# Asking for the rows of two expert tiles from SyncE instead of GpSimd

## The chip, the cores and the metric

The kernel runs on one core of a Trainium2 chip. The metric is the device time of one execution in microseconds (us). Five engines work side by side, each through its own program in order, and meet at semaphores: TensorE (matmuls and transposes), VectorE, ScalarE, GpSimd and SyncE. SyncE here computes nothing: it asks for DMA transfers and waits. GpSimd computes a little and asks for the transfers whose rows are picked by an index.

## The reference

A cross-attention stage over 16 sequences of 112 tokens (width 256) is followed by a four-layer transformer. Each layer is

```
h = rms(x, ln1_w[l]);  x = clip(x + attention(h, wq[l], wk[l], wv[l], wo[l]), -100, 100)
h = rms(x, ln2_w[l])
logits = h @ wr[l]                      # 8 experts, the best two of each token
for e in range(8):
    out += comb[..., e] * ((silu(h @ wg[e]) * (h @ wu[e])) @ wd[e])   # 256 -> 512 -> 256
x = clip(x + out, -100, 100)
```

The change touches the way in which tokens reach their experts in these four layers; everything is float32.

## The kernel before

A layer has an attention stage, which goes through 16 sequences, and an expert stage, which goes through 35 tiles (`NT`) of 128 token rows (`SLOT`), each tile for one expert. Between the two stages the tokens are sorted by expert: GpSimd scatters each token's row (256 values and four more) twice into a buffer `sorted_x` in device memory, by positions that VectorE has worked out. The scatters come in two parts: those of the first 9 sequences (`scattered[0]`) go out during the attention stage, and tiles 0 to 7 (`WHOLE` is 8) need only them. Those of the last 7 sequences (`scattered[1]`, 14 transfers) go out when the expert stage has begun, and tiles from 8 on need both parts.

A tile T goes through these steps. The rows are loaded from `sorted_x` into one of two buffers `xe[u]`, u being T's parity. TensorE turns them with two transposes (`turn_tile`, L899), ScalarE copies the result to `xeT[u]` (`copy_tile`, L1282) and VectorE copies two columns of the rows (`copy_factors`, L1808), after which `xe[u]` is free (semaphore `m_r`). TensorE multiplies with the expert's gate and up weights (`up`, L905, eight matmuls), ScalarE and VectorE make the hidden block of it (L1292, L1814, L1816), the block is turned, and TensorE multiplies it with the down weights (`down`, L931). The result is stored (`store_tile`, L415).

How the hidden block is turned depends on the tile. Up to tile 5 (`EARLY` is 6) TensorE does it, and the down projection of a tile comes one tile later. From tile 6 on VectorE rearranges 32 x 32 blocks (`blocks`, L1824), SyncE stores them in four transfers (`store_hidden`, L425) and, when these have landed, loads them back in the order that the down projection wants (`load_hidden`, L437); the down projection then comes two tiles later. So there is one tile, number 7, behind whose matmuls no down projection stands. In a tile TensorE's order is: gate matmuls, up matmuls, the transposes of the next tile, the down projection of an earlier tile. VectorE's order is: the hidden block of T (`hidden`), `copy_factors` of T + 1, `blocks` of T, the copy of an earlier result.

SyncE's program for the expert stage is `layer_io`. It goes in pairs of tiles (`pair`): in each tile it asks for the rows of the tile two further on, stores the hidden block, stores a result, and asks for the hidden block. For the pair of tiles 6 and 7 it leaves out the rows (`load=False`): those of tiles 8 and 9 are asked for by GpSimd at the end of `move_rows`, behind its last scatter, with semaphores of their own (`ld_late`). After that GpSimd arranges the next layer's attention weights (`arrange_weights`, L551 and L554) and then waits until enough expert tiles are stored (`ahead`, L563). From the pair of tiles 8 and 9 on, SyncE's program is a loop.

Of the kernel before, what the change touches and what calls it, by code (L numbers as in the profile page):

```python
# [13 lines left out]
B, S, D = 16, 112, 256  # L14
# [4 lines left out]
FF, E, TOPK = 512, 8, 2  # L19
# [8 lines left out]
SLOT = 128  # L28
DECS = 5
PARTS = ((0, 9), (9, 16))  # L30
# [3 lines left out]
WHOLE = -(-(PARTS[0][1] * S * TOPK - E * (SLOT - 1)) // SLOT)  # L34
NT = B * S * TOPK // SLOT + E - 1
TILES = ((NT + 1) // 2, NT // 2)
# [75 lines left out]
def xattn_ffn(nc, x, ctx_1024, w_sim, b_sim, W_qv, b_qv, ln1_w, ln2_w, wq, wk, wv, wo, wr, wg, wu, wd, const, out):  # L112
    with ExitStack() as stack:
        def sb(name, shape, dt=F32):
            return stack.enter_context(nc.sbuf_tensor(name, shape, dt))

        def sem(name):
            return stack.enter_context(nc.semaphore(name))
# [4 lines left out]
        sorted_x = nc.dram_tensor("sorted_x", [HROWS, DX], F32, kind="Internal").ap()  # L123
# [53 lines left out]
        xe = [sb(f"xe{u}", [128, DX])[:, :] for u in range(2)]  # L177
# [83 lines left out]
        ld_xe = [sem(f"ld_xe{i}") for i in range(2)]  # L261
        st_ye = [sem(f"st_ye{i}") for i in range(2)]
        st_hid = [sem(f"st_hid{i}") for i in range(2)]
        ld_hid = [sem(f"ld_hid{i}") for i in range(2)]
        ld_late = [sem(f"ld_late{i}") for i in range(2)]
        st_res, st_zero, st_out, ld_res = sem("st_res"), sem("st_zero"), sem("st_out"), sem("ld_res")
        gathered = [sem(f"gathered{i}") for i in range(2)]
        late = [sem(f"late{b}") for b in range(PARTS[0][1], B)]
        scattered = [sem(f"scattered{i}") for i in range(2)]
# [18 lines left out]
        m_r, m_h, m_y, m_z = (sem(n) for n in ("m_r", "m_h", "m_y", "m_z"))  # L288
# [16 lines left out]
        def alone(engine):  # L305

            engine.sem_inc(passed, 1)
# [11 lines left out]
        def _(sp):  # L319
# [76 lines left out]
            def layer_io(l, last):  # L396
# [9 lines left out]
                def load_tile(T, u, peeled=False):  # L406
                    if not peeled:

                        sp.wait_ge(m_r, l * NT + T - 1)
                        alone(sp)  # L410
                    sp.dma_start(xe[u], sorted_x[bass.ds((NT - 1) * SLOT - T * SLOT, SLOT), :]).then_inc(ld_xe[u], 16)

                def store_tile(T, u):
                    sp.wait_ge(m_y, l * NT + T + 1)
                    sp.dma_start(sorted_y[bass.ds(T * SLOT, SLOT), :], ye[u]).then_inc(st_ye[u], 16)  # L415

                def store_hidden(T, u, n):

                    sp.wait_ge(m_z, l * 2 * HID + T - EARLY + 1)
                    alone(sp)  # L420
                    if not (isinstance(T, int) and T < EARLY + 2):
                        sp.wait_ge(ld_hid[u], l * HID * 16 + n * 16)
                        alone(sp)
                    for r in range(4):
                        sp.dma_start(hid_d[u][:, :, r, :].rearrange("h (c i) x -> i (h c) x", c=4),  # L425
                                      hidB[u][32 * r:32 * r + 32, :].rearrange("i (g x) -> i g x", g=8)).then_inc(st_hid[u], 16)

                def load_hidden(T, u, n):

                    sp.wait_ge(st_hid[u], l * HID * 64 + n * 64 + 64)  # L430
                    alone(sp)
                    if isinstance(T, int) and T < EARLY + 2:
                        sp.wait_ge(m_dn, l * NT + EARLY)
                    else:
                        sp.wait_ge(m_dn, l * NT + T - 1)
                    alone(sp)
                    sp.dma_start(hidG[u].rearrange("p (h x) -> p h x", h=2),  # L437
                                  hid_d[u].rearrange("h p r x -> p h (r x)")).then_inc(ld_hid[u], 16)
# [6 lines left out]
                def between(piece):  # L445

                    if piece == 0:
                        sp.wait_ge(p_wo, (l + 1) * B)
                    if last:
                        gs = slice(GB * piece, GB * piece + GB)  # L450
                        sp.dma_start(res_l[:, gs, :], res_d[:, gs, :]).then_inc(ld_res, 16)
                    else:
                        out_weights(l + 1, piece)
# [9 lines left out]
                def pair(i, first=False, pieces=False, load=True, blocks=False):  # L463
                    for u in range(2):
                        if load:
                            load_tile(i * 2 + u + 2, u)
                        if pieces:
                            between(i * 2 + u)
                        if blocks:
                            store_hidden(i * 2 + u, u, i - EARLY // 2)  # L470
                        if not first:
                            store_tile(i * 2 + u - 2, u)
                        if blocks:
                            load_hidden(i * 2 + u, u, i - EARLY // 2)

                pair(0, first=True, pieces=True)
                pair(1, pieces=True)
                for i in range(2, WHOLE // 2 - 1):
# [18 lines left out]
            for l in range(L):  # L497
                layer_io(l, l == L - 1)
# [4 lines left out]
        def _(pool):  # L503
# [115 lines left out]
            def scatter_first(l, a, z):  # L619

                if a == 0:
                    pool.wait_ge(d_pos, l * 2 + 1)
                    alone(pool)
                for b in range(a, z):
                    scatter(0, b)

            def move_rows(l):

                scatter_first(l, SOONER[1], PARTS[0][1])
                out_factors(l, 1)  # L630
                pool.wait_ge(d_pos, l * 2 + 2)
                alone(pool)
                for b in range(*PARTS[1]):
                    scatter(1, b)
                pool.wait_ge(scattered[1], (l + 1) * 16 * (B - PARTS[0][1]) * TOPK)
                for u in range(2):
                    pool.wait_ge(m_r, l * NT + WHOLE + u - 1)
                    row = (NT - 1 - WHOLE - u) * SLOT
                    pool.dma_start(xe[u], sorted_x[row:row + SLOT, :]).then_inc(ld_late[u], 16)

            def ahead(l):

# [11 lines left out]
            for i in range(-4, B + 4):  # L654
# [16 lines left out]
                if ZERO_FROM <= i < B:  # L671
                    n = i - ZERO_FROM
# [14 lines left out]
            for b in range(PARTS[0][1], B):  # L687
                i = b - PARTS[0][1]
# [6 lines left out]
        def _(pe):  # L695
# [129 lines left out]
            def layer(l, last_layer):  # L825
# [62 lines left out]
                wr_l = wr_s[:, bass.ds(l, 1), :, :].rearrange("p a k e -> p (a k) e")  # L888

                def turn_tile(T, u, n, bank=5):  # L890
                    if isinstance(T, int) and WHOLE <= T < WHOLE + 2:
                        pe.wait_ge(ld_late[u], (l + 1) * 16)
                    else:
                        late_one = 0 if isinstance(T, int) and T < WHOLE else 1
                        pe.wait_ge(ld_xe[u], (l * (TILES[u] - 1) - late_one) * 16 + n * 16)
                    if not (isinstance(T, int) and T < 2):
                        pe.wait_ge(m_xT, l * NT + T)
                    for k in range(KD):
                        last = pe.transpose(ps[:, bank, k * SLOT:k * SLOT + SLOT],  # L899
                                            xe[u][:, 0:D].rearrange("p (m k) -> p k m", k=KD)[:, k], ident)  # L900
                    last.then_inc(m_tx, 1)
# [1096 lines left out]
```

## Time and profile before

| | before |
|---|---|
| runs | 1915.98 us median of 3 (1915.91 to 1919.41) |
| the profiled execution | 1918.16 us, of it 1916.3 us between first and last instruction (span) |
| TensorE matmuls busy | 1843.1 us, 96% of the span |
| VectorE, ScalarE, GpSimd busy | 66%, 50%, 28% |
| mean granted TensorE clock | 0.992 |
| rows of tiles, asked by SyncE | 132 transfers of 130.0 KB, 2.4 us to landing (median) |
| rows of tiles, asked by GpSimd | 8 transfers of 130.0 KB, 2.8 us to landing (median) |

The profile is of one execution. Busy times leave out waits and the issuing of DMAs. A row of a timeline gives the start, the duration, the engine (SPq is SyncE's queue of requests), the line of the kernel, what is written and read, and how many instructions were merged; in brackets stands how long the engine had been idle and what ended that. The duration of a DMA request is the time for which the engine is held by it; the transfer lands later.

### The profile page before, as it was taken

To read this page: it belongs to the slowest core of one execution; us is meant where nothing else is said; L and a number is where in the kernel's file an instruction comes from. 1 tells how busy PE (TensorE), PEld (TensorE's weight loads), DVE (VectorE), ACT (ScalarE), POOL (GpSimd) and SP (SyncE) were. 2 spreads that over 40 slices of the span, in tenths; PEclk is the share of its full clock that TensorE was granted. 3 is DMA by queue.
4 is the path that set the end of the run, shared out by engine and by line. 5 is a ranking of instruction groups with operands and counts; after the bars stand their busy time and mean duration, and the time that the engine had idled before them with its cause. 6 is when DMAs were issued, how large, how long until landed. Compare 5 with 4: busy or idle time off the path is not lost.

```text
span 1916.3 us, 36427 instructions
## 1 busy us (share of the span) xinstructions
PE 1843.1 (96%) x10640; PEld 1361.8 (71%) x10641; DVE 1256.4 (66%) x3013; ACT 953.1 (50%) x3629; POOL 538.8 (28%) x712
## 2 busy tenths in 40 slices
PE   6999999999999999999999999999999999999993
PEld 4788888766668888765667888765667888765662
DVE  3676768654467878754467788754466788754465
ACT  4546776632226776732225777632225777642220
POOL 3652212440032332430032233431032332520023
PEclk9999999999999999999999999999999999999997
DMA  6322220245662330236562430236663330135664
GB/s 163 111 88 105 100 100 2 84 106 146 146 156 86 136 114 6 84 95 147 146 161 80 134 127 6 84 82 146 148 159 90 115 129 29 51 89 139 148 175 133
DMA packets 244412, 208.17 MB, mean 109 GB/s; under 512 B 136995, under 2 KB 215541, under 8 KB 244149
## 3 DMA queue, kind: packets, MB, share of 16 engines
q1 hardware_dynamic: 229928, 170.54, 32.5%
q0 software_dynamic: 13952, 35.33, 6.3%
q8 instruction: 82, 1.34, 0.3%
q14 instruction: 70, 0.57, 0.1%
q10 hardware_dynamic: 380, 0.38, 0.1%
HBM read 135.23 MB, written 70.95 MB: 108 GB/s over the span
## 4 chain that ended last, share of the span: by engine, by line
PE 69%; DVE 10%; ACT 9%; POOL 4%; issue 4%; DMA 2%; SPq 2%; POOLq 0%; DVEq 0%; ACTq 0%
PE ps L905 23%; PE ps L931 12%; ACT parena L1243 8%; PE ps L791 7%; PE ps L871 6%; PE ps L847 3%; PE ps L821 3%; PE ps L836 3%; PE ps L799 2%; DVE rope L1566 2%; POOL qk L584 2%; PE ps L773 2%; DVE rmax L1586 2%; DVE rope L1570 2%; PE ps L899 2%
## 5 line engine op out<-in xcount | busy, mean ns | idle before, releaser
L905 PE MATMUL ps<-arena,xeT 128*128 x1120 | 511.0, 593 | 3.6 <-ACT xeT L1282 3.6
L1243 ACT ACTIVATE parena<-ps,nmax 112x112 f32<-112x112 f32 x1024 | 345.4, 388 | 112.6 <-DVE nmax L1587 112.6
L905 PEld LDWEIGHTS ps<-arena,xeT 128*128 128x128 f32 x1120 | 209.7, 190 | 193.7 <-issue 187.5
L584 POOL TENSOR_TENSOR qk<-qk,rope 128x448 f32<-128x448 f32 x128 | 146.2, 1143 | 551.6 <-DVE rope L1570 551.4
L1292 ACT ACTIVATE parena<-ps,er 128x512 f32<-128x512 f32 x140 | 96.2, 687 | 375.5 <-PE ps L905 371.9
L791 PE MATMUL ps<-xnT,wqk_s 128*128 128x224 f32 x1280 | 273.6, 357 | 0.0
L563 POOL DMA_INDIRECT y_in<-sorted_y,pos x114 | 111.3, 977 | 486.5 <-DMA sorted_y<-tarena 383.4
L1243 ACT ACTIVATION_READ_ACCUMULATOR parena<-ps,nmax 112x1 f32 x1024 | 247.2, 241 | 0.0
L871 PE MATMUL ps<-wo_s,oT 128*112 128x256 f32 x1024 | 237.9, 385 | 1.3 <-issue 1.3
L791 PEld LDWEIGHTS ps<-xnT,wqk_s 128*128 128x128 f32 x1280 | 233.5, 191 | 3.4 <-ACT parena L1243 0.4
L1814 DVE SCALAR_TENSOR_TENSOR parena<-parena,ps 128x512 f32<-128x512 f32 x140 | 96.2, 687 | 193.9 <-ACT parena L1292 193.9
L871 PEld LDWEIGHTS ps<-wo_s,oT 128*112 128x112 f32 x1024 | 175.7, 177 | 43.0 <-issue 2.0
L1586 DVE TENSOR_REDUCE rmax<-ps 112x8 f32<-112x896 f32 x128 | 139.0, 1086 | 57.3 <-PE ps L821 57.0
L1282 ACT ACTIVATE xeT<-ps,ln2T 128x128 f32<-128x128 f32 x280 | 87.4, 364 | 175.1 <-PE ps L899 173.6
L931 PE MATMUL ps<-arena,tarena 128*128 x672 | 160.1, 381 | 1.4 <-ACT tarena L1298 0.8
L614 POOL DMA_INDIRECT sorted_x<-x_sb,pos_x x128 | 126.0, 984 | 108.1 <-DVE pos_x L1745 72.7
L1252 ACT ACTIVATE tarena<-ps 112x448 f32<-112x448 f32 x256 | 130.4, 585 | 33.9 <-PE ps L836 33.2
L1816 DVE SCALAR_TENSOR_TENSOR parena<-parena,er,ps 128x512 f32<-128x512 f32 x140 | 104.6, 747 | 59.4 <-PE ps L905 58.9
L1596 DVE TENSOR_TENSOR parena<-parena,rrec 112x896 f32<-112x896 f32 x128 | 139.8, 1092 | 4.6 <-DVE rrec L1595 0.2
L931 PEld LDWEIGHTS ps<-arena,tarena 128*128 128x128 f32 x672 | 124.8, 195 | 13.9 <-issue 2.2
L1256 ACT ACTIVATE oT<-ps 128x448 f32<-128x448 f32 x128 | 69.7, 545 | 126.3 <-PE ps L847 126.1
L836 PE MATMUL ps<-cst,parena 112*112 112x112 f32 x1024 | 119.7, 259 | 5.3 <-DVE parena L1596 4.0
(187 smaller groups left out, 2751.8 us busy)
## 6 DMA issues: line engine op xcount, KB each, us to landing
sorted_y<-tarena SPq DMA_DIRECT2D x140, 128.0 KB
xe<-sorted_x SPq DMA_DIRECT2D x132, 130.0 KB, 2.4
arena<-in_L_ffn_wg_dram SPq DMA_DIRECT2D x32, 512.0 KB, 3.6
arena<-in_L_ffn_wu_dram SPq DMA_DIRECT2D x32, 512.0 KB, 4.5
arena<-in_L_ffn_wd_dram SPq DMA_DIRECT2D x32, 512.0 KB, 5.6
hid_d<-tarena SPq DMA_DIRECT2D x224, 64.0 KB
tarena<-hid_d SPq DMA_DIRECT2D x56, 256.0 KB, 2.7
hid_d<-parena SPq DMA_DIRECT2D x224, 64.0 KB
```

Source lines behind the costliest of these rows:

```text
L563: pool.indirect_dma_start(out=y_in[:, b % 2, k, :], out_offset=None, in_=sorted_y[0:FIRST * SLOT, :] if b < PARTS[0][1] else sorted_y, in_ ...
L584: pool.tensor_tensor(q, q, rope[m % 2][:, :], ALU.add).then_inc(g_rope, 1)
L614: pool.indirect_dma_start(out=sorted_x if h == 0 else sorted_x[0:HROWS - WHOLE * SLOT, :], out_offset=bass.IndirectOffsetOnAxis(ap=pos_x[: ...
L791: last = pe.matmul(ps[:, bank, x * TN:x * TN + TN], wqk_s[:, k, n, :], xnT[:, g % 2, k, :], start=(k == 0), stop=(k == KD - 1))
L836: last = pe.transpose(ps[0:S, 4 + j, i * S:i * S + S], prob[:, p * 8 + j * 4 + i, :], ident[0:S, 0:S])
L871: last = pe.matmul(ps[0:S, 6, 0:D], oT[:, p, i * S:i * S + S], wo_s[:, 4 * p + i, :], start=(p == 0 and i == 0), stop=(p == 1 and i == 3))
L905: last = pe.matmul(ps[:, bank, :], xeT[u][:, k, :], w[:, bass.ds(e * 1024 + k * 512, 512)], start=(k == 0), stop=(k == KD - 1))
L931: last = pe.matmul(ps[:, 6, u * D:u * D + D], chunk, wd_s[:, bass.ds(e * 1024 + c * D, D)], start=(c == 0), stop=(c == 3))
L1243: last = act.activation(prob[:, n, :], ps[0:S, bank, h * S:h * S + S], ACT.Exp, bias=nmax[:, b % 2, n:n + 1], scale=SCALE, accum_out=rsum[ ...
L1252: act.activation(probT[:, unit, :], ps[0:S, 4 + unit % 2, 0:GN], ACT.Copy).then_inc(a_pt, 1)
L1586: step(dve.tensor_reduce(rmax[:, hs].rearrange("p (n h) -> p n h", n=2), heads(b, p), AX_X, ALU.max))
L1596: dve.tensor_tensor(prob[:, hs, :], prob[:, hs, :], bc(rrec[:, hs], 2, [S, 8, S]), ALU.mult).then_inc(d_norm, 1)
```

## The change

SyncE asks for the rows of tiles 8 and 9 where it left them out before, at the end of each half of that pair, behind the request for the hidden block of tile 6 or 7; ahead of tile 8's it waits for the second part of the scatters. GpSimd's two requests with their waits go, and so do the two semaphores; TensorE then counts all row loads of a parity on one semaphore.

```diff
@@ layer_io, pair(i, first=False, pieces=False, load=True, blocks=False)
                         if blocks:
                             load_hidden(i * 2 + u, u, i - EARLY // 2)
+                        if not load:
+                            if u == 0:
+                                sp.wait_ge(scattered[1], (l + 1) * 16 * (B - PARTS[0][1]) * TOPK)
+                            load_tile(i * 2 + u + 2, u)
@@ move_rows
                 for b in range(*PARTS[1]):
                     scatter(1, b)
-                pool.wait_ge(scattered[1], (l + 1) * 16 * (B - PARTS[0][1]) * TOPK)
-                for u in range(2):
-                    pool.wait_ge(m_r, l * NT + WHOLE + u - 1)
-                    row = (NT - 1 - WHOLE - u) * SLOT
-                    pool.dma_start(xe[u], sorted_x[row:row + SLOT, :]).then_inc(ld_late[u], 16)
@@ turn_tile
-                    if isinstance(T, int) and WHOLE <= T < WHOLE + 2:
-                        pe.wait_ge(ld_late[u], (l + 1) * 16)
-                    else:
-                        late_one = 0 if isinstance(T, int) and T < WHOLE else 1
-                        pe.wait_ge(ld_xe[u], (l * (TILES[u] - 1) - late_one) * 16 + n * 16)
+                    pe.wait_ge(ld_xe[u], l * 16 * TILES[u] + n * 16)
```

## Rows read from the trace of the kernel before

**Rows 1.** Page, parts 1 and 4: busy engines, and the chain that ended last.

```profile
PE 1843.1 (96%) x10640; PEld 1361.8 (71%) x10641; DVE 1256.4 (66%) x3013; ACT 953.1 (50%) x3629; POOL 538.8 (28%) x712
...
PE 69%; DVE 10%; ACT 9%; POOL 4%; issue 4%; DMA 2%; SPq 2%; POOLq 0%; DVEq 0%; ACTq 0%
```

**Rows 2.** Waits, 96 us on and all: waiter, releaser: us in total, times, longest.

```profile
PE ps L836 <- DVE parena L1596: 4.0, 4, 1.0
...
PE ps L899 <- DMA xe<-sorted_x: 1.7, 5, 0.7
...
POOL y_in L563 <- DMA sorted_y<-tarena: 383.4, 4, 100.2
```

**Rows 3.** Timeline, first layer, tiles 6 to 9: start us, us, engine, line.

```profile
423.71 1.83 SPq L425 DMA_DIRECT2D hid_d<-tarena  x4
423.81 3.60 PE L905 MATMUL ps<-arena,xeT 128*128 x8
...
425.31 1.18 POOL L639 DMA_DIRECT2D xe<-sorted_x  x2 [2.29 <-DMA sorted_x<-x_sb,pos_x]
...
427.11 0.38 SPq L437 DMA_DIRECT2D tarena<-hid_d  x1
...
428.07 0.51 PE L899 MATMUL ps<-cst,xe 128*128 128x128 f32 x2 [0.67 <-DMA xe<-sorted_x]
...
428.72 0.70 DVE L1824 STREAM_TRANSPOSE parena<-parena 128x512 f32<-128x512 f32 x1
...
429.47 3.69 PE L905 MATMUL ps<-arena,xeT 128*128 x8 [0.89 <-ACT xeT L1282]
429.51 1.83 SPq L425 DMA_DIRECT2D hid_d<-parena  x4
...
432.89 0.38 SPq L437 DMA_DIRECT2D oT<-hid_d  x1
433.00 0.39 PE L899 MATMUL ps<-cst,xe 128*128 128x128 f32 x2
...
433.88 0.37 SPq L411 DMA_DIRECT2D xe<-sorted_x  x1
```

**Rows 4.** Timeline, second and fourth layer, the same place.

```profile
860.04 1.18 POOL L639 DMA_DIRECT2D xe<-sorted_x  x2 [1.91 <-DMA sorted_x<-x_sb,pos_x]
...
862.15 0.38 SPq L437 DMA_DIRECT2D tarena<-hid_d  x1
...
862.66 0.51 PE L899 MATMUL ps<-cst,xe 128*128 128x128 f32 x2 [0.26 <-DMA xe<-sorted_x]
...
1733.05 0.38 SPq L437 DMA_DIRECT2D tarena<-hid_d  x1
...
1733.54 0.51 PE L899 MATMUL ps<-cst,xe 128*128 128x128 f32 x2 [0.28 <-DMA xe<-sorted_x]
```

**Rows 5.** Timeline, fourth layer, tile 10's rows: asked for by SyncE, and first use.

```profile
1741.17 0.36 SPq L411 DMA_DIRECT2D xe<-sorted_x  x1
...
1743.70 0.37 PEld L899 LDWEIGHTS ps<-cst,xe 128*128 128x128 f32 x2 [0.50 <-DMA xe<-sorted_x]
```

**Rows 6.** One line's instructions: landing of SyncE's loads (L411), then GpSimd's (L639).

```profile
DMA to landing us min/median/max: 1.9/2.4/4.5
...
DMA to landing us min/median/max: 2.5/2.8/3.6
```

**Rows 7.** Timeline of TensorE in the start-up, around a wait for a transfer.

```profile
37.32 1.46 PE L773 MATMUL ps<-arena 128*112 128x256 f32 x6
...
40.81 1.09 PE L702 MATMUL ps<-cst,arena 125*128 125x125 f32 x6 [1.38 <-DMA arena<-in_ctx_dram]
...
42.06 2.77 PE L773 MATMUL ps<-arena 128*112 128x256 f32 x6
```

**Rows 8.** Windows: us, busy of five engines, granted clock, DMA share, GB/s.

```profile
42.06:44.62 2.56, 2.56 (x8) 1.90 (x7) 0.59 (x2) 1.10 (x3) 0.14 (x1) 0.50 1.01 217
...
428.00:433.00 5.00, 4.04 (x10) 1.95 (x11) 1.76 (x4) 1.31 (x3) 3.74 (x18) 1.00 0.66 149
```

More of the change, by code:

```diff
@@ L264, in xattn_ffn @@
         ld_hid = [sem(f"ld_hid{i}") for i in range(2)]
-        ld_late = [sem(f"ld_late{i}") for i in range(2)]
         st_res, st_zero, st_out, ld_res = sem("st_res"), sem("st_zero"), sem("st_out"), sem("ld_res")
```

## The prediction

> **What bounds the kernel now.** I read the busy shares first, then the chain of work that ended last: TensorE is busy for 96% of the span and carries 69% of the chain [rows 1]. A change that delays no matmul costs nothing, and a delay of a matmul in the expert stage moves everything behind it. The table of waits comes next, for where TensorE still waits once the start-up is over: no group is larger than 4.0 us in all (1.0 us a time), and for rows of expert tiles (L899) it waits 1.7 us in five places. GpSimd's largest wait is for stored expert tiles, four times, 383.4 us in all [rows 2]: its next duty after the rows of tiles 8 and 9 has some 100 us of room in each layer.
>
> Then the timeline of the first layer around tiles 6 to 9 [rows 3], whose four parts the change sets against each other:
> - GpSimd asks for tiles 8 and 9 at 425.31, as soon as the last scatters have landed. TensorE ends tile 7's gate and up matmuls at 427.41 (423.81 + 3.60), waits 0.67 us for tile 8's rows and turns them from 428.07 on. Tile 7 is the one tile with no down projection behind it, so 0.89 us pass until ScalarE's copy lets tile 8's first matmul start at 429.47; no change of loads touches this second gap.
> - SyncE meanwhile asks for the four stores of tile 6's hidden block (423.71 to 425.54), waits for them to land, and asks for the block's return at 427.11.
> - VectorE rearranges tile 7's hidden block at 428.72, after it has copied two columns of tile 8's rows: in its program that copy stands first. So SyncE's stores for tile 7 (429.51) come behind tile 8's rows.
> - SyncE asks for tile 7's block at 432.89, and for tile 10's rows at 433.88.
>
> **The change part by part.** It removes two row loads per layer from GpSimd's queue (8 in all) and puts them into SyncE's, each behind the request for the hidden block of tile 6 or 7. SyncE executes in order, so the two requests take their place behind its waits for the hidden stores to land. The bytes, the buffers and TensorE's order of work stay.
>
> *The wait for the scatters on SyncE.* They had landed by 425.31, and SyncE comes to the wait after 427.49 (427.11 + 0.38). In the second layer GpSimd's requests start at 860.04, SyncE's for the hidden block at 862.15 [rows 3, 4]. The wait is over some 2 us before it is reached and costs only its instruction. Behind it stand the load of tile 10 and the stores for tile 8. Tile 10 is turned a down projection and eight matmuls (3.6 us alone) after tile 9, and its load is now the next request behind tile 9's, so it is in time.
>
> *Tile 8.* From the start of the request for tile 6's block I add 0.38 for that request, 0.10 for the two waits, and 2.50 from the request for rows to the first transpose. The 0.10 is an estimate between 0 and 0.61, the gap from 433.27 to 433.88 at the loop's entry, which has register work that this unrolled place lacks [rows 3]. The 2.50 follows a load of SyncE behind a hidden block: asked at 1741.17, used at 1743.70, 2.53 us [rows 5]; all 132 loads of SyncE land in 1.9 to 4.5 us, median 2.4, GpSimd's in 2.5 to 3.6, median 2.8 [rows 6]. The new request stands closer behind the 256 KB of the hidden block than those in the loop, which is worth up to 0.3 us (to GpSimd's median); I take nothing for it. Tile 8's transposes then start at 430.09 instead of 428.07 (2.02 later), at 865.13 instead of 862.66 (2.47) and at 1736.03 instead of 1733.54 (2.49); the third layer is taken like its neighbours (2.48). Sum: 9.5 us [rows 3, 4].
>
> *Tile 9.* Count from the start of tile 8's transposes. The stores for tile 7's block start 1.44 us later (429.51 against 428.07), the block is asked for 3.38 us after that, and 0.38 + 0.10 + 2.50 bring tile 9's rows: 7.80 us. TensorE is ready for them at 4.93 (433.00). It waits 2.87 us per layer, where it waits for nothing now: 11.5 us. A turn that starts from a wait takes 0.51 instead of 0.39 us [rows 3]: 0.5 us more. The down projection of tile 6 stands behind the transposes of tile 9, so it is not available as cover, and what comes after is as dense as now.
>
> *The clock.* Tile 8's wait becomes 2.68 us (427.41 to 430.09), with the 0.89 behind it. The start-up shows what such a gap can do: after a wait of 1.38 us six matmuls take 2.77 us, where the same six took 1.46 before it [rows 7], and the granted clock in that stretch is 0.50, the 1.2 GHz level; the present gaps of 0.67 and 0.89 us leave the clock at 1.00, the 2.4 GHz level [rows 8]. So I expect the clock to fall at tile 8. A doubled stretch there costs 1.3 us (2.77 less 1.46) and falls on tile 8's own matmuls, which have 2.87 us to spare before tile 9's rows arrive. What gets through is the slower turn of tile 8, about 0.2 us per layer (half of 0.39), 0.8 us in all; the bounds are 0 and 5.2 us, four times 1.3, if the clock falls again at tile 9, where nothing waits behind. I take 0.8, since the fall at tile 8 fills part of tile 9's gap and leaves about 1.6 us of it. The Trainium skill (TensorE: Matmul & The Clock Gate, section HAM oscillation) has it that a loop in which TensorE waits for a DMA at each tile is throttled in the wait and begins each tile cold; by that the upper bound would be due, a sum of 26.7 us. The trace has no second gap so soon behind a slow stretch that could settle it.
>
> *GpSimd.* It loses a wait of 2.29 us and two requests of 1.18 us together, and begins the arranging of the next layer's weights some 3.5 us earlier, which ends in the wait of about 100 us named above. I count it at nothing; the gain is bounded by nothing that waits for it.
>
> **Sum.** 9.5 + 11.5 + 0.5 + 0.8 = 22.3 us on the profiled execution, 1918.16 us: 1940.5 us, its span from 1916.3 to 1938.6. That execution is 2.2 us above the median of the timed runs, 1915.98, within which the same waits stand; the median becomes 1938.3 us. Lower ends: a landing 0.5 us shorter in eight places (4.0), no time for the waits (0.8) and no clock fall (0.8) leave 16.7 us. Upper ends: the loop's 0.61 in eight places (4.1), 0.3 us each for the crowded queue (2.4) and the clock's 5.2 (4.4 more) make 33 us.
>
> **Rivals.**
> *A second clock fall (slower still).* The clock falls at tile 9 too, each time before 5.5 us of dense work (down projection of tile 6 and tile 9's matmuls). For it: the 1.38 us gap was enough once. Against it: the whole of the present 1.56 us at tile 8 was not. 22.3 + 4.4 = 26.7: 1942.7 us.
>
> *Only tile 8 pays.* If tile 7's block were rearranged before tile 8's rows are touched, SyncE would be through with it in time and tile 9's term would go: 9.5 + 0.8 = 10.3, 1926.3 us. Against it stands the order on VectorE, where the rearranging starts 0.65 us behind the first transpose (428.72 against 428.07), and in the code. It would need SyncE's second round to be 2.87 us shorter.
>
> *SyncE's request is the quicker one (not slower).* SyncE's loads land in 2.4 us where GpSimd's take 2.8, so if SyncE reached the request when the scatters land, tile 8's wait would shrink by 0.4 us a layer, at most by the 1.7 us of waits that there are: 1914.4 us. This decides only if SyncE asks before 425.57 (428.07 less 2.50); it sits in its wait for tile 6's stores until 427.1, 1.5 us too late, and nothing in the change shortens that wait. The Trainium skill (DMA: Bandwidth & Descriptors, section Issuing engine by pattern) gives simple loads to Sync and calls its path generally faster; by that rule alone the edit is a gain. The landing medians bear out the rule, and the order in SyncE's queue overrules it.
>
> *The delay is given back.* If some later point of the layer waited for work that began before tile 8, the delay would vanish in it: about 1916 us. It needs 5 us of TensorE waits per layer to vanish in; the largest group has 1.0 us per layer, and GpSimd's gathers wait for the stored tiles, which move along.
>
> **How the numbers follow.** Forecast (two stalls, the clock's cost mostly hidden) 0.60, with its own range 1934 to 1942 us; second clock fall 0.22; only tile 8 0.09; given back 0.04; quicker request 0.03; anything faster than these 0.02. Changes within 0.2% (3.8 us) can't be told from none here: same takes the given-back and the quicker case, 0.07; faster 0.02; slower 0.91. The range 1932 to 1946 us leaves out the cases near 1926 and below (0.18) and little above.
>
> **What will show it.** In the changed profile GpSimd's 8 loads are gone and SyncE has 140. Each layer has two waits of TensorE at L899's place for rows, 2.4 to 2.8 us before tile 8 and up to 2.9 before tile 9, less where the clock has stretched tile 8; TensorE's waits on these loads sum to some 18 to 23 us. Tile 8's request stands about 0.5 us behind the one for tile 6's block, and no wait on SyncE ends with a scatter. The granted clock drops in the 10 us from tile 8's rows on. All stretches behind tile 9 keep their length. I am wrong if the two waits are there but the span grows by less than 16 us (then something behind gives time back), if tile 9 waits for nothing, or if the waits are longer than 3.5 us (then the loads land late behind the hidden block).

## The result, and the profile after

| | before, run beside it | after |
|---|---|---|
| median of the runs | 1918.26 us (8 runs, 1915.91 to 1922.82) | 1946.73 us (7 runs, 1939.9 to 1950.36) |
| ratio | | 1.0142, 95% interval 1.0124 to 1.0159 |
| profiled execution, its span | 1918.16, 1916.3 us | 1944.04, 1942.2 us |
| mean granted clock | 0.992 | 0.988 |

The change makes the kernel slower by 1.4%, 27 us by the ratio (0.0142 x 1918.26) and 25.9 us by the two profiled spans. The forecast was 22.3 us. On the median that the prediction started from, the ratio gives 1915.98 x 1.0142 = 1943.2 us, inside its range; the plain median of 1946.73 stands 0.7 us above the range's upper end, beside runs of the kernel before that were 2.3 us higher as well. The prediction's own upper ends add up to 33 us (1949 us), so its range of 1932 to 1946 us was drawn tighter than its terms allow.

The page's parts 1 and 4 of the changed kernel, for [rows 1]: busy engines, and the chain that ended last.

```profile
PE 1857.2 (96%) x10640; PEld 1367.4 (70%) x10641; DVE 1256.9 (65%) x3013; ACT 953.4 (49%) x3629; POOL 535.2 (28%) x704
...
PE 73%; DVE 9%; ACT 8%; issue 3%; DMA 3%; POOL 3%; SPq 1%; POOLq 0%; DVEq 0%; ACTq 0%
```

TensorE shows the same 96%: the busy share hides the loss, because 14.1 us of the 25.9 are counted as busy (1857.2 less 1843.1). They are the same 10640 matmuls, some of them at a lower clock.

The waits of the changed kernel, for [rows 2] (waiter, releaser: us in total, times, longest):

```profile
PE ps L893 <- DMA xe<-sorted_x: 15.6, 9, 2.9
...
POOL y_in L566 <- DMA sorted_y<-tarena: 422.7, 4, 109.2
```

TensorE's waits for rows (the turn is now L893, gate and up L899, down L925) went from 1.7 to 15.6 us, and GpSimd's long wait for stored tiles only grew.

The timeline of the first layer, the same place as [rows 3] (SyncE's stores are now L424, the hidden block L436, the rows L410):

```profile
424.39 3.60 PE L899 MATMUL ps<-arena,xeT 128*128 x8
...
427.73 0.38 SPq L436 DMA_DIRECT2D tarena<-hid_d  x1
...
428.23 0.39 SPq L410 DMA_DIRECT2D xe<-sorted_x  x1
...
430.90 0.50 PE L893 MATMUL ps<-cst,xe 128*128 128x128 f32 x2 [2.91 <-DMA xe<-sorted_x]
...
431.52 0.70 DVE L1818 STREAM_TRANSPOSE parena<-parena 128x512 f32<-128x512 f32 x1
...
432.29 5.39 PE L899 MATMUL ps<-arena,xeT 128*128 x8 [0.89 <-ACT xeT L1276]
432.31 1.82 SPq L424 DMA_DIRECT2D hid_d<-parena  x4
...
435.69 0.38 SPq L436 DMA_DIRECT2D oT<-hid_d  x1
...
436.19 1.37 SPq L410 DMA_DIRECT2D xe<-sorted_x  x2
...
438.80 0.51 PE L893 MATMUL ps<-cst,xe 128*128 128x128 f32 x2 [1.11 <-DMA xe<-sorted_x]
...
439.75 3.53 PE L925 MATMUL ps<-arena,tarena 128*128 x8 [0.45 <-issue]
...
446.70 0.39 PE L893 MATMUL ps<-cst,xe 128*128 128x128 f32 x2
```

Read it as a relay. SyncE asks for tile 6's block at 427.73 and for tile 8's rows 0.50 us later; TensorE, ready at 427.99, turns them at 430.90. Only then comes VectorE's rearranging (431.52), then the stores (432.31), the block (435.69), tile 9's rows and tile 10's in one breath (436.19), and TensorE's turn of tile 9 at 438.80. Tile 8's own matmuls take 5.39 us instead of 3.69, and the down projection behind tile 9 takes 3.53 instead of 1.90.

The granted clock of these stretches in the changed kernel, for [rows 8] (window, its length, busy time of five engines, granted clock, DMA share, GB/s):

```profile
424.00:431.00 7.00, 4.09 (x12) 1.78 (x11) 2.07 (x4) 0.69 (x1) 4.85 (x23) 1.00 0.53 130
431.00:436.00 5.00, 4.11 (x8) 1.89 (x9) 0.84 (x3) 1.31 (x3) 0.00 (x0) 0.72 0.40 79
436.00:440.00 4.00, 2.44 (x7) 0.93 (x6) 2.03 (x4) 0.57 (x2) 0.00 (x0) 0.92 0.49 132
440.00:446.00 6.00, 6.00 (x15) 3.82 (x15) 0.68 (x3) 0.74 (x2) 0.00 (x0) 0.72 0.37 70
```

The two windows at 0.72 hold a stretch at each level: from 433.3 to 436.4 us the granted clock is 0.50, the 1.2 GHz level, and from 439.8 to 442.6 it is 0.54. So the clock fell twice in this layer, once behind each wait. At tile 8 it fell not in the wait but behind it: the turn at 430.90 still took 0.50 us, and the clock was 1.00 until 433.2. Taken from the same timelines, the distances between TensorE's first instructions in all four layers:

| us from | before | after |
|---|---|---|
| tile 7's first matmul to tile 8's turn | 4.26, 3.86, 3.76, 3.87 | 6.51, 6.40, 6.47, 6.32 |
| tile 8's turn to tile 9's | 4.93 in each | 7.90, 8.12, 7.90, 8.15 |
| tile 9's turn to tile 10's | 5.39, 5.39, 5.39, 5.40 | 7.90, 6.17, 6.16, 6.30 |

The differences sum to 9.95, 12.35 and 4.96 us: 27.3 us, against 25.9 us between the spans. The whole loss sits in these three steps of each layer; what is left over, 1.4 us of the other sign, is spread over the rest of the layers.

### The profile page after: what moved, and what is told of

Same layout as the page of the kernel before. It is cut to its first block, busy times and chain, and to the rows that moved or that the text cites. A ratio compares the mean times of both kernels' runs of the same rounds, so it can differ in the third digit from the quotient of the medians.

```text
span 1942.2 us, 36431 instructions
## 1 busy us (share of the span) xinstructions
PE 1857.2 (96%) x10640; PEld 1367.4 (70%) x10641; DVE 1256.9 (65%) x3013; ACT 953.4 (49%) x3629; POOL 535.2 (28%) x704
## 4 chain that ended last, share of the span: by engine, by line
PE 73%; DVE 9%; ACT 8%; issue 3%; DMA 3%; POOL 3%; SPq 1%; POOLq 0%; DVEq 0%; ACTq 0%
PE ps L899 23%; PE ps L925 12%; ACT parena L1237 8%; PE ps L789 7%; PE ps L869 6%; PE ps L845 4%; PE ps L819 3%; PE ps L834 3%; PE ps L797 2%; PE ps L771 2%; DVE rope L1560 2%; POOL qk L587 2%; PE ps L893 2%; DVE rmax L1580 2%; DVE rope L1564 2%
## 5 line engine op out<-in xcount | busy, mean ns | idle before, releaser
L899 PE MATMUL ps<-arena,xeT 128*128 x1120 | 519.1, 601 | 3.6 <-ACT xeT L1276 3.6
L899 PEld LDWEIGHTS ps<-arena,xeT 128*128 128x128 f32 x1120 | 212.9, 193 | 198.8 <-issue 192.5
L925 PE MATMUL ps<-arena,tarena 128*128 x672 | 162.1, 384 | 3.0 <-issue 2.1
L925 PEld LDWEIGHTS ps<-arena,tarena 128*128 128x128 f32 x672 | 125.6, 196 | 16.8 <-issue 4.7
```

The source lines that it names most:

```text
L899: last = pe.matmul(ps[:, bank, :], xeT[u][:, k, :], w[:, bass.ds(e * 1024 + k * 512, 512)], start=(k == 0), stop=(k == KD - 1))
L925: last = pe.matmul(ps[:, 6, u * D:u * D + D], chunk, wd_s[:, bass.ds(e * 1024 + c * D, D)], start=(c == 0), stop=(c == 3))
```

## The experiments

The theory after the result: the loss is the place in SyncE's queue, the relay makes two waits of it, and the slow clock is mostly hidden in the second one. Its rivals: SyncE as the asking engine, crowding of its DMA queue, the clock itself, GpSimd's earlier release.

### Does the place cost, or the engine that asks?

Both requests stand at the head of the pair, ahead of tile 6's stores (no other line differs from the changed kernel):

```diff
                         if load:
                             load_tile(i * 2 + u + 2, u)
+                        elif u == 0:
+                            sp.wait_ge(scattered[1], (l + 1) * 16 * (B - PARTS[0][1]) * TOPK)
+                            load_tile(i * 2 + 2, 0)
+                            load_tile(i * 2 + 3, 1)
...
-                        if not load:
-                            if u == 0:
-                                sp.wait_ge(scattered[1], (l + 1) * 16 * (B - PARTS[0][1]) * TOPK)
-                            load_tile(i * 2 + u + 2, u)
```

> SyncE waits for the scatters and asks for both tiles' rows at the head of the pair, ahead of tile 6's stores. If only the place costs, the rows come when GpSimd's came or 0.2 us sooner (2.5 against 2.76 us from request to turn), tile 9 waits for nothing, the stores of tile 6 start about 2.5 us later and the block still lands before its down projection: 0 to 1.5 us below the kernel before, no difference that can be told. Rival one, SyncE as the asking engine costs by itself: 10 us or more above. Rival two, the late stores of tile 6 are paid at its down projection: 1 to 2 us per layer, 4 to 8 us above.

Measured: 1921.47 us (12 runs) against 1920.36 for the kernel before, ratio 1.0009, interval 1.0000 to 1.0018. The timeline of this kernel's first layer, with the request, the turn of tile 8 and that of tile 9:

```profile
425.07 0.80 SPq L410 DMA_DIRECT2D xe<-sorted_x  x2
...
427.15 0.51 PE L893 MATMUL ps<-cst,xe 128*128 128x128 f32 x2 [0.19 <-DMA xe<-sorted_x]
...
432.08 0.39 PE L893 MATMUL ps<-cst,xe 128*128 128x128 f32 x2
```

From request to turn it takes 2.08 us here, less than GpSimd's 2.76 in [rows 3], and tile 9 follows by 4.93 us, as before. In the other three layers TensorE's matmuls wait for no rows at tile 8. SyncE is the faster asker and the loss is gone: the engine is not the cause, the place is. The Trainium skill (DMA: Bandwidth & Descriptors, section Issuing engine by pattern) has the path of Sync as generally faster than GpSimd's, and the trace agrees: from the request until TensorE takes the rows up, tile 8 needs 2.08 to 2.17 us in the four layers here and 2.55 to 2.76 us in the kernel before. TensorE's waits at tile 8 that were to be gained are too small to show in the time (1.7 us in [rows 2]).

In the next kernel each request stands at the head of its own half, tile 9's behind the request for tile 6's block (the lines at the end of the half go):

```diff
-                        if load:
-                            load_tile(i * 2 + u + 2, u)
+                        if u == 0 and not load:
+                            sp.wait_ge(scattered[1], (l + 1) * 16 * (B - PARTS[0][1]) * TOPK)
+                        load_tile(i * 2 + u + 2, u)
```

> As the kernel with both requests at the head, but tile 9's at the head of its own half, behind the request for tile 6's block and ahead of tile 7's stores. The block of tile 6 is asked for some 0.4 us sooner than there, and tile 9's request comes about 4 us later, which leaves some 0.7 us before TensorE wants it: the same time as with both at the head, within 1 us of the kernel before. Rival: the 0.7 us are used up, and tile 9 waits 0.5 us or more with 0.8 us for the turn from a wait: 5 us above.

Measured: 1919.59 us (12 runs), ratio 0.9991, interval 0.9979 to 1.0003. As expected, the same time as before, but two effects cancel in it. Tile 8 is turned 0.3 to 0.8 us sooner behind tile 7's first matmul than in the kernel before. Tile 10 is turned 5.95, 6.20, 6.15 and 6.30 us after tile 9 instead of 5.39, although TensorE's matmuls wait for tile 9's rows in the last layer alone, 0.06 us. The section on the prediction comes back to this. Neither of the two kernels beats the kernel before by anything that can be told.

Now the requests stand ahead of the request for the hidden block, but behind the stores (the same lines, moved up):

```diff
+                        if not load:
+                            if u == 0:
+                                sp.wait_ge(scattered[1], (l + 1) * 16 * (B - PARTS[0][1]) * TOPK)
+                            load_tile(i * 2 + u + 2, u)
                         if blocks:
                             load_hidden(i * 2 + u, u, i - EARLY // 2)
```

> The changed kernel, with the requests for rows ahead of the request for the hidden block instead of behind it, so ahead of SyncE's wait for the stores to land, and behind its four stores and the result's store. If the place in SyncE's queue is what costs, the request for tile 8 comes at about 2.3 us behind the first of these stores instead of 3.9, and tile 8 is turned 0.6 to 1.0 us later than in the kernel before (2.5 after the change), tile 9 6.4 us after tile 8 instead of 7.9 (4.93 before): 4 x (0.8 + 1.5 + 0.8) = 12 us above the kernel before, up to 4 us more for the clock. Rival, a load of SyncE's is slow whatever its place: within 4 us of the changed kernel.

Measured: 1928.66 us against 1920.36, ratio 1.0046 (1.0028 to 1.0063), 8.3 us where 12 were expected. In its first layer tile 8 is turned 4.70 us after tile 7's first matmul, and tile 9 6.62 us after tile 8, with no wait for rows at tile 9: tile 8's matmuls at the low clock (5.39 us) set that distance, and tile 10 follows after 5.53. In the other three layers tile 8's matmuls take 3.70 us, tile 9 waits 0.99 to 1.09 us for its rows and is turned 6.08 to 6.17 us after tile 8. So the same two requests cost nothing that can be told at the head, 0.4% behind the stores, and 1.4% behind the wait for these stores to land as well.

### One tile at a time

SyncE asks for tile 8 only; GpSimd asks for tile 9 behind its last scatter, on a semaphore of its own (TensorE's count of the loads, changed to match, is left out here and in the next edit):

```diff
-                        if not load:
-                            if u == 0:
-                                sp.wait_ge(...)
-                            load_tile(i * 2 + u + 2, u)
+                        if not load and u == 0:
+                            sp.wait_ge(...)
+                            load_tile(i * 2 + u + 2, u)
...
+                pool.wait_ge(scattered[1], (l + 1) * 16 * (B - PARTS[0][1]) * TOPK)
+                pool.wait_ge(m_r, l * NT + WHOLE + 1 - 1)
+                row = (NT - 1 - WHOLE - 1) * SLOT
+                pool.dma_start(xe[1], sorted_x[row:row + SLOT, :]).then_inc(ld_late[1], 16)
```

> SyncE asks for tile 8 as after the change, GpSimd for tile 9 behind its last scatter. Tile 8's transposes come 2.5 us later per layer, 9.9 us. If the changed kernel hid the slow clock of tile 8's matmuls (5.2 to 6.5 us instead of 3.7) in tile 9's wait, that wait is gone here and the slow clock shows: 1.5 to 2.8 us more per layer, 16 to 21 us in all, and tile 9 waits for no rows. Rival: the slow clock costs nothing in itself, 10 us.

Measured: 1936.51 us against 1920.63, ratio 1.0077 (1.0056 to 1.0099), 15.9 us. TensorE in its first layer (turn L902, matmuls L908):

```profile
428.81 0.51 PE L902 MATMUL ps<-cst,xe 128*128 128x128 f32 x2 [2.96 <-DMA xe<-sorted_x]
430.20 5.39 PE L908 MATMUL ps<-arena,xeT 128*128 x8 [0.89 <-ACT xeT L1285]
435.43 0.39 PE L902 MATMUL ps<-cst,xe 128*128 128x128 f32 x2
```

Tile 9 waits for nothing, and yet it is turned 6.62 us after tile 8 instead of 4.93: the slow matmuls now stand in the open (5.89, 6.11 and 5.39 us long in the other layers). In this profile tile 8's turn comes 10.3 us later in the four layers together and the slow matmuls add 8.4 us, 1.7 to 2.6 a layer. This execution took 1939.21 us, the longest of the four runs; of the median's 15.9 us some 6 are then left for the clock, if the wait costs 10 in every run. The same slow stretch is in the changed kernel, where it is covered by tile 9's wait.

SyncE asks for tile 9 only, GpSimd for tile 8 (the same edit the other way round):

```diff
+                        if not load and u == 1:
+                            sp.wait_ge(...)
+                            load_tile(i * 2 + u + 2, u)
...
+                pool.wait_ge(scattered[1], (l + 1) * 16 * (B - PARTS[0][1]) * TOPK)
+                pool.wait_ge(m_r, l * NT + WHOLE + 0 - 1)
+                row = (NT - 1 - WHOLE - 0) * SLOT
+                pool.dma_start(xe[0], sorted_x[row:row + SLOT, :]).then_inc(ld_late[0], 16)
```

> GpSimd asks for tile 8 as before the change, SyncE for tile 9 as after it. If the order of SyncE's queue sets tile 9's wait, tile 8 keeps its wait of under 0.7 us and tile 9's transposes start 7.8 us after tile 8's (4.93 before): 4 x 2.9 = 11.6 us, and 4 x 0.77 = 3.1 us for a turn that starts from a wait (what the changed kernel showed behind tile 9), 14.7 us together. With the clock falling in this gap, at full rate before it and with nothing behind to hide it, another 1.5 to 2 us per layer: 21 to 23 us. Rival one, the gap doesn't move the clock: 14.7 us and 1.00 throughout. Rival two, tile 9's wait is only a consequence of tile 8's late rows: under 3 us in all.

Measured: 1948.87 us against 1920.63, ratio 1.014 (1.0118 to 1.0162), 28 us: as much as the whole change, and 5 to 7 us more than the theory allowed. The timeline of the second layer shows where (turn L902, down L934, VectorE's copy of two columns L1811, its rearranging L1827, SyncE's rows L411):

```profile
869.11 0.51 PE L902 MATMUL ps<-cst,xe 128*128 128x128 f32 x2 [0.28 <-DMA xe<-sorted_x]
...
869.65 2.58 DVE L1811 COPY er<-xe 128x2 f32<-128x2 f32 x1
...
872.14 0.70 DVE L1827 STREAM_TRANSPOSE parena<-parena 128x512 f32<-128x512 f32 x1
...
876.81 1.31 SPq L411 DMA_DIRECT2D xe<-sorted_x  x2
...
879.51 0.71 PE L902 MATMUL ps<-cst,xe 128*128 128x128 f32 x2 [5.31 <-DMA xe<-sorted_x]
...
880.41 3.78 PE L934 MATMUL ps<-arena,tarena 128*128 x8 [0.20 <-issue]
```

Two things add up. In the second and third layer the relay starts 2.4 us late, because VectorE's copy of two columns, 0.16 us elsewhere, takes 2.58 us (2.55 in the third); it ends within 0.1 us of the last of GpSimd's copies for the next layer's weights. And the clock falls behind tile 9's wait in all four layers, with nothing behind to hide it: tile 10 is turned 8.62, 8.94, 8.39 and 9.08 us after tile 9, where the changed kernel needs 6.2 without a fall. That is 2.2 to 2.9 us per fall.

The first of the two was put to the test with GpSimd's arranging held back, else the same kernel. The semaphore in the edit counts ScalarE's copies of turned tiles, so the arranging comes behind tile 9's turn, and not behind tile 10's as the expectation has it: in the first layer GpSimd's copies begin at 435.65 us, tile 9's turn at 434.20 and tile 10's at 440.33.

```diff
                 pool.dma_start(xe[0], sorted_x[row:row + SLOT, :]).then_inc(ld_late[0], 16)
+                pool.wait_ge(m_xT, l * NT + WHOLE + 2)
```

> The kernel in which SyncE asks for tile 9 alone, with GpSimd's arranging of the next layer's weights put behind tile 10's turn. There VectorE's copy of two columns of tile 8's rows took 2.58 us in the second and 2.55 us in the third layer, both until GpSimd's copies ended. If it is GpSimd's copies that hold it up, it takes 0.16 to 0.2 us here in every layer, tile 9 follows tile 8 by 8.2 to 8.4 us in all four layers instead of 10.4 and 10.6 in those two, and the time falls by 4 to 5 us to some 1943 us, 22 to 24 us above the kernel before. Rival: the copy waits for something else of that moment, and the time stays.

Measured: 1938.30 us against 1916.87, ratio 1.0112 (1.0086 to 1.0139), 21.4 us above the kernel before instead of 28; the two intervals overlap, so the trace must show the effect. The instructions that write the two columns, first in the kernel without this wait, then with it (minimum, median and longest, ns):

```profile
L1811 DVE COPY er<-xe x140: 158/161/2577, 382.5 to 1910.1; 128x2 f32<-128x2 f32 x140
```

```profile
L1812 DVE COPY er<-xe x140: 159/163/291, 381.0 to 1895.5; 128x2 f32<-128x2 f32 x140
```

The long copies are gone and tile 9 follows tile 8 by 7.92, 8.02, 8.19 and 8.17 us, where it was 10.40 and 10.62 us in the second and third layer: the rival falls. The clock does not fall behind tile 9's wait of 2.84 us in the first layer (tile 10 follows after 6.13 us); it does in the other three. In the changed kernel tile 8's rows come so late that GpSimd's copies are over (its last begins at 428.62 in the first layer), so there the copy takes 0.17 us.

### The relay through VectorE

VectorE rearranges tile 7's block ahead of its copy of tile 8's columns:

```diff
                     hidden(T, u)
+                    sooner = isinstance(T, int) and T == WHOLE - 1
+                    if sooner:
+                        blocks(T, u, n - u - EARLY // 2)
                     copy_factors(T + 1, 1 - u)
-                    if not (isinstance(T, int) and T < EARLY):
+                    if not (isinstance(T, int) and T < EARLY) and not sooner:
                         blocks(T, u, n - u - EARLY // 2)
```

> The changed kernel, with VectorE rearranging tile 7's hidden block ahead of its copy of two columns of tile 8's rows. If tile 9's wait comes from the chain copy, rearranging, stores, block, rows, the stores for tile 7 start about 1.2 us before tile 8's transposes instead of 1.4 us after them, tile 9's rows arrive about 5.3 us after tile 8's and its wait all but goes (under 0.4 us). Then tile 8's slow clock has nothing to hide behind: 10 us for tile 8 and 1.5 to 2.8 us per layer for the clock, 16 to 21 us above the kernel before. Rival: tile 9's wait comes from crowding on SyncE's DMA queue, and stays above 2 us; the time stays within 3 us of the changed kernel's.

Measured: 1937.46 us against 1920.63, ratio 1.0085 (1.0062 to 1.0108), 16.8 us. The timeline of its first layer:

```profile
427.60 0.71 DVE L1818 STREAM_TRANSPOSE parena<-parena 128x512 f32<-128x512 f32 x1
...
428.40 1.82 SPq L424 DMA_DIRECT2D hid_d<-parena  x4
...
429.56 0.70 PE L893 MATMUL ps<-cst,xe 128*128 128x128 f32 x2 [2.87 <-DMA xe<-sorted_x]
...
431.15 6.05 PE L899 MATMUL ps<-arena,xeT 128*128 x8 [0.89 <-ACT xeT L1276]
...
432.27 1.36 SPq L410 DMA_DIRECT2D xe<-sorted_x  x2
...
437.04 0.39 PE L893 MATMUL ps<-cst,xe 128*128 128x128 f32 x2
```

The rearranging now stands ahead of tile 8's turn, tile 9's rows are asked for 2.7 us after that turn instead of 5.3, and tile 9 waits for none. So the second wait comes from the relay; crowding of the queue is out. By the medians about 10 us come back. In this profile, a slower run of the four (1939.84 us), the distance from tile 8's turn to tile 9's still takes 9.7 us more in sum than before the change, since tile 8's slow matmuls (6.05 us) now decide it; the distance from tile 9's turn to tile 10's is back at 5.39 us in every layer.

### What the clock costs in the changed kernel

Matmuls that nobody needs fill the places where TensorE waits for the rows of tiles 8 and 9; their result goes into a bank that nobody reads:

```diff
+                    if isinstance(T, int) and T in (WHOLE - 1, WHOLE):
+                        for c in range(5):
+                            pe.matmul(ps[:, 4, :], xeT[u][:, c % KD, :], wg_s[:, 0:512], start=True, stop=True)
                     if not end:
                         turn_tile(T + 1, 1 - u, n)
```

> The changed kernel with five more matmuls of 512 columns on TensorE ahead of the transposes of tile 8 and of tile 9, in the places where it waits for rows; their result lands in a bank that nobody reads, so nothing else is changed. If the gaps drop the clock, it stays at 1.00 here; tile 8's own matmuls take 3.7 us instead of 5.2 to 6.5; tile 9's rows come no sooner, since SyncE's chain sets them, so its wait grows back to 2.9 us less the filler; what is saved is only the slow stretch behind tile 9: 0 to 2 us per layer, 1940 to 1943 us with little spread. Rival: the slow clock at tile 8 carries part of the loss (as it would if the wait for tile 9 were not longer than it): 6 us or more below the changed kernel, under 1938 us.

Measured: 1949.00 us against 1920.63, ratio 1.0147 (1.0129 to 1.0165). The filler was mis-sized: one float32 matmul is two instructions here, so that five take 4.46 us and not the 2.2 that I had counted, and tiles 8 and 9 waited for the filler. The clock stayed at 1.00, but on the cost of the clock this run is inconclusive. With three matmuls instead of five (`range(3)`):

> As the kernel with the filler, but with three matmuls instead of five in both places, 2.7 us by the ten instructions of 4.46 us that the five turned out to be, so a little under the wait of 2.8 us. Their result is read by nobody. If the waits' length comes from SyncE's chain and the clock only adds the slow stretch behind tile 9, tile 8 is turned as late as in the changed kernel (6.3 to 6.5 us after tile 7's first matmul), tile 9 7.9 to 8.1 us after tile 8, the clock stays at 1.00, tile 10 follows tile 9 by 5.4 to 6.2 us (6.2 to 7.9 there): 22 to 25 us above the kernel before, 1.5 to 4 us below the changed kernel run beside it, and the runs lie closer together. Rival: the slow clock is not what spreads the changed kernel's runs, and both come out equal.

Beside it ran the changed kernel again:

> The changed kernel once more, beside the two others of this call: 1.0142 times the kernel before, 24 to 30 us above it, between 1940 and 1950 us from run to run, with a slow stretch behind tile 9 in some of the four layers (one of four in its first profile).

Measured: 1945.47 us (1.0155, 1.014 to 1.0171) with the short filler and 1945.58 us (1.0146, 1.013 to 1.0161) without, the kernel before at 1917.32. TensorE and the window of the first layer with the short filler (filler L1063):

```profile
426.25 2.74 PE L1063 MATMUL ps<-arena,xeT 128*128 128x512 f32 x6
...
429.33 0.51 PE L893 MATMUL ps<-cst,xe 128*128 128x128 f32 x2 [0.34 <-DMA xe<-sorted_x]
...
430.74 3.70 PE L899 MATMUL ps<-arena,xeT 128*128 x8 [0.90 <-ACT xeT L1279]
434.27 2.74 PE L1063 MATMUL ps<-arena,xeT 128*128 128x512 f32 x6
...
437.16 0.50 PE L893 MATMUL ps<-cst,xe 128*128 128x128 f32 x2
...
438.11 2.00 PE L925 MATMUL ps<-arena,tarena 128*128 x8 [0.45 <-issue]
...
443.38 0.39 PE L893 MATMUL ps<-cst,xe 128*128 128x128 f32 x2
```

```profile
426.00:440.00 14.00, 12.16 (x34) 5.90 (x34) 3.92 (x8) 1.94 (x5) 1.23 (x6) 1.00 0.39 98
```

The clock stays at the 2.4 GHz level, tile 8's matmuls are back at 3.70 us, and nothing is gained: tiles 8 and 9 are turned as late as without the filler, because the rows set the time. I had expected 1.5 to 4 us of gain and closer runs; the rival, that both come out equal, holds, and the spread of the runs is no smaller either (1943.62 to 1950.83). In its second profile the changed kernel shows a fall at tile 8 in every layer and none at tile 9 (tile 10 follows 6.22, 6.17, 6.13 and 6.30 us after tile 9): the fall at tile 9 of the first profile is the exception, and costs 1.7 us when it comes.

### GpSimd's earlier release

GpSimd waits for its scatters to land again, as in the kernel before, and then arranges the weights:

```diff
                 for b in range(*PARTS[1]):
                     scatter(1, b)
+                pool.wait_ge(scattered[1], (l + 1) * 16 * (B - PARTS[0][1]) * TOPK)
```

> The changed kernel, with GpSimd again waiting for its scatters to land before it arranges the next layer's weights, about 2 us per layer. If GpSimd's earlier release is worth nothing, as forecast, the same time as the changed kernel beside it within 2 us. Rival: GpSimd's copies, beginning sooner, collide with other engines' work less or more, and the time moves by 3 us or more.

Measured: 1943.55 us, 1.0136 (1.012 to 1.0151), 2.0 us below the changed kernel beside it, with overlapping intervals. Nothing that can be told from zero.

## Why the prediction was right, and where it missed

- **Direction and mechanism** were right. Two waits per layer, set by the place behind SyncE's waits for the hidden stores and by the relay through VectorE: shown by the timeline and by moving the requests (loss gone), and by VectorE's order (second wait gone). The wait for the scatters ended nothing on SyncE, and tile 10 was in time.
- **Tile 8:** forecast 9.5 us, measured 9.95. The request came 0.50 us behind that for the block (forecast 0.48); from request to turn it took 2.67 us in the first layer and 2.49 to 2.62 in the others (forecast 2.50). The crowding behind the hidden block, which I took as nothing, is worth about 0.1 us a load.
- **Tile 9:** forecast 11.5 us, measured 12.35 (13.1 in the second profile), for the most part for the same reason: from request to turn it took 2.61 to 2.78 us.
- **The turn from a wait: the step that failed.** I compared the lengths of the two transposes, 0.51 against 0.39 us in [rows 3], and put 0.5 us; and I expected every stretch behind tile 9 to keep its length. The right comparison was from one turn to the next thing that TensorE does. The down projection starts 0.23 us after tile 9's turn before (433.23 against 433.00) and 0.95 us after it now (439.75 against 438.80), and then takes 2.00 instead of 1.90 us where the clock is full. In layers two to four tile 10 follows 0.77 to 0.90 us later: with a like share of the first layer 3.3 us in all, 2.8 more than forecast. The row has the hole as an idle of 0.45 us that no semaphore ends ("issue").

The trace shows what fills it. TensorE's program reads the number of tile 6's expert behind the wait for tile 9's rows (`expert_of`, L936 before and L930 after). Before the change it reads it at 429.99 us, 3 us before tile 9's turn, while matmuls are queued up; now it can do so only when the rows have come. The read in the first layer, before and after:

```profile
L936 PEldq TENSOR_LOAD <-tile_e x1: 302/302/302, 430.0 to 430.0; - x1
```

```profile
L930 PEldq TENSOR_LOAD <-tile_e x1: 300/300/300, 438.8 to 438.8; - x1
```

In all four layers after the change the read starts with the weight load of tile 9's turn, and the first matmul of the down projection follows it by 0.90 to 1.03 us. An idle TensorE is not needed for this: with each request at the head of its own half, tile 9's rows come just in time for the matmuls, the read still starts only with them (432.82 us in the first layer), the down projection follows by 0.99 to 1.15 us, and tile 10 comes 0.6 to 0.9 us late. Where tile 9's rows come early (the rearranging put first, or SyncE asking for tile 8 alone), the distance is 5.39 us again. So the term to price was what stands behind the wait in TensorE's program, and not the turn.

- **The clock:** the fall at tile 8 came in every layer and was hidden, as forecast (0.8 us, by the short filler about nothing). The second fall, the rival at 0.22, came in one of eight layers of the two profiles. Its price was too low in the bounds: 1.3 us per fall against 1.7 here and 2.2 to 2.9 where only tile 9 waits. The rule that I had set against the trace, from the Trainium skill (TensorE: Matmul & The Clock Gate, section HAM oscillation), that the clock is throttled in each wait, is borne out for the long waits at full rate (2.7 to 5.5 us): a fall at tile 8 in every layer of the two profiles, and at tile 9 in seven of eight layers where it alone has such a wait. It is not for a second wait behind a slow stretch, whose matmuls fill most of the gap: one fall in eight.
- **GpSimd:** forecast nothing, measured nothing that can be told.
- **The sum.** The misses add up to what was measured between the turns: 22.3 + 0.45 (tile 8) + 0.85 (tile 9) + 2.8 (behind tile 9's turn) + 1.7 (the one second fall) - 0.8 (the slow turn, not seen in the first profile) = 27.3 us.
- **The forecast sum of TensorE's waits** (18 to 23 us) missed, at 15.6: matmuls at half rate turn idle time into busy time. The distances between the turns show the loss, the idle time does not.
- **The rivals:** "only tile 8 pays" needs VectorE's order changed, and then still costs 16.8 us, because I had not let the slow clock stand in the open. "SyncE's request is the quicker one" is true of the request (2.08 against 2.76 us) and was decided by the place. Nothing was given back later.

## What to carry to other kernels

A queue that executes in order charges a moved request for every wait that stands ahead of it, however soon its own condition is met: read off where the engine stands at the moment the data could be asked for. Follow the late data once round, to see whether it delays the request for the next data; here one late tile made a second one. Price a stall by the distance between two fixed points of the bound engine's work, and not by its idle time or by one instruction's length, since the clock fills gaps with slower work. Look also at what stands behind the wait in the waiting engine's own program: here a late transfer held up the read of a number, and cost time even where no matmul had to wait for the transfer itself.

## What the runs showed of the hardware

- A VectorE copy of 128 x 2 elements took 2.58 us while GpSimd copied 128 x 128 blocks, and ended within 0.1 us of the last of these; with GpSimd's copies moved away the longest took 0.29 us. The Trainium skill (SBUF — State Buffer, section Who interferes with whom) has a VectorE copy in a two-port mode and GpSimd share a pair of ports by an exclusive lock, which whoever issues first keeps for a whole instruction; that this copy ran in such a mode no trace here shows. The measured hold is longer than one of GpSimd's copies (0.23 to 0.3 us each). In the kernel before, the same copy beside the same GpSimd work took at most 0.34 us; why it was held up in two layers of one kernel and not there stays open.
- Rows that come late cost TensorE about 0.8 us behind the turn here, because its program reads the next expert's number only after them: from that read to the first matmul that needs it 0.86 to 1.15 us passed in the runs where the rows came late, whether the matmuls of the turn had to wait for them or not. The longer transposes are 0.12 us.
- A load of 130 KB took SyncE 2.08 to 2.17 us from request to use with no load of a hidden block close ahead of it, and 2.5 to 2.8 us right behind such a load of 256 KB on the same queue.
- The clock need not fall in the wait itself: in the first layer of the changed kernel, after tile 8's wait of 2.91 us, the granted clock was 1.00 for 2.3 us from the start of the turn, and then 0.50. In two layers of its second profile the same turn took 0.70 us instead of 0.50, so there it had fallen by then.
